# Decoder layer, cross-attention stage: all tiles unrolled, key logits in two PSUM banks and one slot ahead, query logits in one

## The chip, the cores and the metric

The kernel runs on one core of a Trainium2 chip. The core has TensorE (PE, matmuls and transposes), VectorE (DVE), ScalarE (ACT), GpSimd (POOL) and a queue for DMAs (SP). Each engine works through its own list of instructions in order; semaphores are the only tie between them. The metric is device time in microseconds (us) of one execution, lower is better.

## The reference

One decoder layer over 1024 tokens of 512 channels: self-attention with 4-bit weights, then a linear cross-attention, then a ternary-weight feed-forward; each is added to its input and layer-normalised. The change lies in the cross-attention only. Its core, for each of 16 sequences:

```python
qh = jnp.einsum('bcn,oc->bon', q, Wq).reshape(b, HEADS, DIM_HEAD, -1)
kh = jnp.einsum('bcn,oc->bon', k, Wk).reshape(b, HEADS, DIM_HEAD, -1)
vh = jnp.einsum('bcn,oc->bon', v, Wv).reshape(b, HEADS, DIM_HEAD, -1)
qh = jax.nn.softmax(qh, axis=-2) * SCALE
kh = jax.nn.softmax(kh, axis=-1)
context = jnp.einsum('bhdn,bhen->bhde', kh, vh)
out = jnp.einsum('bhde,bhdn->bhen', context, qh)
out = jnp.einsum('bcn,oc->bon', out.reshape(b, HIDDEN, -1), Wo) + bo[None, :, None]
norm = jnp.maximum(jnp.sqrt(jnp.sum(out * out, axis=1, keepdims=True)), 1e-12)
return out / norm * g * np.sqrt(DIM)
```

`q` is the input `x` after the first layer norm, `k` and `v` are the context; each has 64 rows and 512 columns for a sequence. The query softmax runs over the 64 channels of a head, the key softmax over the 512 columns.

## The kernel before

Three stages follow each other: self-attention, the cross stage (`cross_block`), feed-forward (`ffn_block`). The cross stage takes about 265 of the 1083 us. It works on 8 tiles of 128 rows (two sequences each) in 8 **slots** per tile; slot `s` of tile `i` has the number `n = 8 i + s`, and `b = s // 4` says which of the two sequences it belongs to. A slot starts one block of 128 key channels and one block of 128 query columns, and does the later steps of blocks that earlier slots started. Each engine has a function `slot(i, s, n)`, and its instructions come in the order written there:

- PE: key logits `kl` (two matmuls, line 970), query logits `ql` (line 976), context product `gm` of block n-2 (999), transposes `trk` of the key block n-1 (1009), transposes `trp` of the query block n-3 (1016). In slots 2 and 6 also the output matrix `nb` (1028), in slot 3 `attend()` into `ob` (959, 16 fp32 matmuls with their parts), in slot 5 the sums of squares (1040), in slot 0 the spread of the norms (1048).
- DVE: key maximum `k_neg` (1063), reciprocal `q_rcp` of block n-2 (1067), `k_bias` (1071), query maximum `q_max` (1075), the subtraction into `p_q` (1078), the sum `q_sum` of block n-1 (1087), then what slots 2, 6 (`m_sb`), 5 (`ss`, variance), 7 (`rn_wide`, `x2_rows`), 1 and 4 add.
- ACT: copy `p_t` of the transposed query block n-4 (1157), exponential `e_k` of the keys (1165), copies `g_t` and `e_t` (1171, 1177), exponential `p_q` of the queries (1182). Slot 4 adds `o_sb` and `sq` (1190, 1191), slot 5 `scale_context` of the next tile (1138), slots 0 and 6 the high halves of a split of context and input, `cs` and `xs` (1145, 1148).
- POOL: the product `p_q` times `q_rcp` of block n-2 (1225); in slots 1 and 6 the low halves of the split (1213, 1217), in slot 5 `rn` (1238) and `rstd` (1242), in slot 2 the residual sum (1235).

Semaphores that matter here: the key logits of slot n wait for the exponential of slot n-1 (`k_exped`, one PSUM bank), the query logits of slot n for the subtraction of slot n-2 (`q_shifted`, two banks). `q_rcp` is one buffer: the reciprocal in slot n waits until POOL has done the product of slot n-1 (`q_normed`). Tiles 0, 1 and 7 to 9 are written out, tiles 2 to 6 run in a hardware loop (`Fori`), where waits on changing counts need register instructions. Tiles 8 and 9 only drain the pipeline.

Of the kernel before, what the change touches and what calls it, by code (L numbers as in the profile page):

```python
# [829 lines left out]
def cross_block(nc, ins, keep, x1_dram, q_dram):  # L830
# [9 lines left out]
    with ExitStack() as ctx:  # L840
# [37 lines left out]
        kl = ps("kl", [P, D], F32)  # L878
        ql = ps("ql", [P, 2, D], F32)
# [17 lines left out]
        def schedule(eng, slot):  # L897

            def tile(i, slots):
                for s in range(slots):  # L900
                    slot(i, s, i * SLOTS + s)

            tile(0, SLOTS)
            tile(1, SLOTS)
            with eng.Fori(2, TILES - 1) as i:
                tile(i, SLOTS)
            tile(TILES - 1, SLOTS)
            tile(TILES, SLOTS)
            tile(TILES + 1, SLOTS)

        @block.sync
        def _(sp):
# [32 lines left out]
            tile(0, True, False)  # L945
            with sp.Fori(1, TILES - 1) as i:
                tile(i, False, False)
            tile(TILES - 1, False, True)
# [5 lines left out]
        def _(pe):  # L954
            def attend():

                for c in range(NT):
# [4 lines left out]

            def slot(i, s, n):
                b, t = s // NT, s % NT
                seq = 2 * i + b
                if live(n, 0, ALL):
                    pe.wait_ge(m["c_split"], 2 * i + b + 1)
                    reached(pe, m["k_exped"], n)
                    for part, w in enumerate((wqk_hi, wqk_lo)):
                        last = nc.tensor.matmul(kl[:], w[:, 1, t * P:(t + 1) * P], cs[:, b, :],  # L970
                                                start=(part == 0), stop=(part == 1))
                    last.then_inc(m["k_logits"], 1)
                    pe.wait_ge(m["x_split"], 2 * i + b + 1)
                    reached(pe, m["q_shifted"], n - 1)
                    for part, w in enumerate((wqk_hi, wqk_lo)):
                        last = nc.tensor.matmul(ql[:, s % 2, :], xs[:, b, t * P:(t + 1) * P], w[:, 0, :],
                                                start=(part == 0), stop=(part == 1))
# [77 lines left out]
        def _(dve):
            nc.vector.memset(half8[:], -0.5).then_inc(m["half8_set"], 1)

            def slot(i, s, n):
                b, t = s // NT, s % NT
                if live(n, 0, ALL):  # L1060
                    dve.wait_ge(m["k_logits"], n + 1)
                    reached(dve, m["k_biased"], n)
                    nc.vector.tensor_reduce(k_neg[:], kl[:], AX.X, ALU.max, negate=True).then_inc(m["k_maxed"], 1)  # L1063
# [4 lines left out]
                if live(n, 0, ALL):  # L1068
# [4 lines left out]
                    q3 = ql[:, s % 2, :].rearrange("p (h d) -> p h d", h=XH)  # L1073
# [60 lines left out]
        def _(act):  # L1134
# [15 lines left out]
            def slot(i, s, n):  # L1150
# [9 lines left out]
                if live(n, 0, ALL):  # L1160
# [4 lines left out]
                    nc.scalar.activation(e_k[:, s % 2, :], kl[:], ACT.Exp, bias=k_bias[:], scale=k_scale,  # L1165
# [38 lines left out]
        def _(pool):  # L1204
# [16 lines left out]
            def slot(i, s, n):  # L1221
# [329 lines left out]
```

## Time and profile before

| | us |
|---|---|
| median of 3 runs | 1083.22 (1082.75 to 1083.29) |
| profiled execution | 1084.66 |
| its span | 1082.9 |
| busy in the span: PE / DVE / ACT / POOL | 958.1 / 814.9 / 497.8 / 369.8 |
| mean duration in the cross stage: `kl` matmul 0.39, `k_neg` 0.69, `q_max` 0.68, `p_q` on POOL 1.04, `rn` on POOL 1.65 | |

The span is the time from the first to the last recorded instruction. Busy time is an average over three stages with different limits; what bounds the cross stage must be read in its own stretch, from about 640 to 905. In a timeline a row gives the start, the duration, the engine, the line, output and inputs, and in brackets how long the engine had been idle and who ended that. Start to start of two instructions can be shorter than the first one's duration, since neighbours overlap a little.

### The profile page before, as it was taken

The page shows a single profiled execution, that of the slowest core. Times are in us where ns is not written, and L with a number is a line of the kernel's source. Part 1 is how long each engine was busy: PE and PEld are TensorE (multiplying, and loading weights), DVE is VectorE, ACT ScalarE, POOL GpSimd, SP SyncE. Part 2 cuts the span into 40 slices and gives each one's busy share as a digit, 9 for nine tenths or more (in the row PEclk, how much of TensorE's full clock was granted, in tenths as well). Part 3 has the DMA queues.
Part 4 walks back from the last instruction along what each step waited for, and adds up shares of the span by engine and source line. Part 5 has one row for each costly group of instructions (what it writes and reads, how often), then busy time and mean ns, then how long its engine had stood idle before and what let it go on. Part 6 is the DMA issues. An engine that isn't in the chain of part 4 may idle for free. (4 is left out here: it accounts for less than half of the span.)

```text
span 1082.9 us, 24456 instructions
## 1 busy us (share of the span) xinstructions
PE 958.1 (88%) x9131; PEld 624.0 (58%) x9131; DVE 814.9 (75%) x1489; ACT 497.8 (46%) x1332; POOL 369.8 (34%) x355
## 2 busy tenths in 40 slices
PE   2269999998999799999999859999989886999997
PEld 0257666776666577777776525555555554444443
DVE  6478888688888799999999739888888964434434
ACT  2146655433333333343433339778777852420330
POOL 1178888222222222222222225455445531000000
PEclk9989999999999899999999879999999997999999
DMA  9930000133334233232222212122222000001001
GB/s 356 415 148 2 2 2 21 38 102 118 99 99 127 69 100 102 75 105 91 92 82 82 92 51 75 38 69 68 68 68 63 30 31 1 1 1 39 1 1 39
DMA packets 42661, 82.87 MB, mean 77 GB/s; under 512 B 5600, under 2 KB 14176, under 8 KB 42432
## 3 DMA queue, kind: packets, MB, share of 16 engines
q1 hardware_dynamic: 41072, 80.48, 22.1%
q8 instruction: 66, 1.08, 0.4%
q10 hardware_dynamic: 1488, 1.02, 0.4%
q14 instruction: 35, 0.29, 0.1%
HBM read 70.99 MB, written 10.49 MB: 75 GB/s over the span
## 5 line engine op out<-in xcount | busy, mean ns | idle before, releaser
L471 PE MATMUL pj<-keep_xt_hi,keep_weights 128*128 128x128 f16 x2560 | 235.7, 221 | 19.2 <-DVE by_sin L656 15.9
L471 PE MATMUL pj<-keep_xt_lo,keep_weights 128*128 128x128 f16 x1280 | 225.8, 221 | 0.0
L471 PEld LDWEIGHTS pj<-keep_xt_hi,keep_weights 128*128 128x128 f16 x2560 | 198.6, 99 | 45.5 <-DVE by_sin L656 24.1
L763 ACT ACTIVATE probs<-probs,neg_max 128x64 f32<-128x64 f32 x256 | 85.9, 336 | 233.4 <-DVE neg_max L671 233.4
L808 POOL TENSOR_TENSOR rot<-by_cos,by_sin 128x640 f32<-128x640 f32 x64 | 98.8, 1543 | 231.2 <-DVE by_sin L656 231.2
L545 PE MATMUL oacc<-keep_weights,c_hi 128*128 128x512 f16 x512 | 155.4, 386 | 2.5 <-DVE c_lo L688 2.5
L471 PEld LDWEIGHTS pj<-keep_xt_lo,keep_weights 128*128 128x128 f16 x1280 | 126.6, 99 | 0.0
L656 DVE TENSOR_TENSOR by_sin<-pj,keep_sin 64x640 f32<-64x640 f32 x128 | 105.2, 822 | 1.7
L1225 POOL TENSOR_TENSOR p_q<-p_q,q_rcp 128x512 f32<-128x512 f32 x64 | 66.8, 1044 | 98.0 <-DVE q_rcp L1067 96.2
L545 PE MATMUL oacc<-keep_weights,c_lo 128*128 128x512 f16 x256 | 98.7, 385 | 0.0
L545 PEld LDWEIGHTS oacc<-keep_weights,c_hi 128*128 128x128 f16 x512 | 47.1, 99 | 51.4 <-DVE c_lo L688 3.1
L1165 ACT ACTIVATE e_k<-kl,k_bias,keep_xfac 128x512 f32<-128x512 f32 x64 | 50.2, 784 | 33.1 <-DVE k_bias L1071 32.9
L1063 DVE TENSOR_REDUCE k_neg<-kl 128x1 f32<-128x512 f32 x64 | 43.9, 686 | 27.0 <-PE kl L970 26.2
L817 POOL TENSOR_TENSOR probs<-probs,rcp 128x256 f32<-128x256 f32 x64 | 39.3, 614 | 66.2 <-DVE rcp L681 66.2
L1439 POOL TENSOR_TENSOR frstd<-fveps,keep_neg_half 128x1 f32<-128x1 f32 x8 | 4.5, 557 | 164.2 <-DVE fveps L1393 164.2
L688 DVE TENSOR_TENSOR c_lo<-pv,c_hi 128x512 f16<-128x512 f32 x64 | 44.2, 691 | 19.2 <-ACT c_hi L772 19.1
L653 DVE TENSOR_TENSOR by_cos<-pj,keep_cos 128x640 f32<-128x640 f32 x64 | 52.3, 817 | 8.2 <-PE pj L471 7.3
L698 DVE TENSOR_TENSOR qk_lo<-rot,qk_hi 128x640 f16<-128x640 f32 x64 | 57.9, 905 | 0.0
L798 POOL TENSOR_TENSOR keep_weights<-ffn_in,keep_weights 128x512 f16<-128x512 f32 (+1 forms) x42 | 44.6, 1068 | 34.1 <-ACT keep_weights L739 28.4
L1376 DVE SCALAR_TENSOR_TENSOR h<-up_ps,keep_up_s,silu 128x512 f32<-128x512 f32 x32 | 24.0, 750 | 38.9 <-PE up_ps L1316 34.3
L478 PE MATMUL pj<-keep_weights,keep_xt_hi 128*128 128x128 f16 x512 | 52.5, 226 | 0.0
L558 PE MATMUL pv<-probs_t,v_rows 64*128 64x256 f32 x256 | 45.5, 431 | 5.5 <-DVE probs L664 3.6
(218 smaller groups left out, 2342.9 us busy)
## 6 DMA issues: line engine op xcount, KB each, us to landing
ffn_in<-in_ffn_w SPq DMA_DIRECT2D x96, 256.0 KB, 3.0
keep_weights<-in_w_int SPq DMA_DIRECT2D x32, 640.0 KB, 18.7
ternary_scratch<-q_out SPq DMA_DIRECT2D x48, 128.0 KB, 1.8
keep_ffn_q<-ternary_scratch SPq DMA_DIRECT2D x24, 256.0 KB, 4.0
keep_weights<-in_x_rows SPq DMA_DIRECT2D x1, 2048.0 KB, 11.2
x_res<-in_x_rows SPq DMA_DIRECT2D x8, 256.0 KB, 2.7
x_scratch<-keep_x_out SPq DMA_DIRECT2D x8, 256.0 KB, 2.1
ffn_in<-in_c_rows SPq DMA_DIRECT2D x8, 256.0 KB, 2.7
```

What stands on the lines that cost most here:

```text
L471: last = nc.tensor.matmul(pj[:, at:at + HD], w[:, g, k, at:at + HD], xs[:, k * P:(k + 1) * P], start=(k == 0 and part == 0), stop=(k == KT ...
L478: last = nc.tensor.matmul(pj[:, QK:PC], xs[:, k * P:(k + 1) * P], w[:, g, k, QK:PC], start=(k == 0 and part == 0), stop=(k == KT - 1 and p ...
L545: last = nc.tensor.matmul(oacc[:, t % 2, :], cs[:, m % 2, cols], w[:, g, h, PC:WC], start=(g == 0 and h == 0 and part == 0), stop=(g == GR ...
L558: last = nc.tensor.matmul(pv[:, b, 0:HS], v_rows[rows, m % NV, :], probs_t[rows, :], start=True, stop=True)
L653: nc.vector.tensor_tensor(by_cos[:].rearrange("p (h t) -> p h t", h=heads), src, cos[:, None, :].to_broadcast([P, heads, P]), ALU.mult)
L656: last = nc.vector.tensor_tensor(out[a:a + HALF], src[b:b + HALF], sin[b:b + HALF, None, :].to_broadcast([HALF, heads, P]), ALU.mult)
L698: nc.vector.tensor_tensor(qk_lo[:], rot[:], qk_hi[:], ALU.subtract).then_inc(qk_split, 1)
L763: last = nc.scalar.activation(probs[:, cols], probs[:, cols], ACT.Exp, bias=neg_max[:, h:h + 1], accum_out=psum_row[:, h:h + 1])
L798: nc.gpsimd.tensor_tensor(weights[:, g, k, 1, a:b], ring[j % RING][:, 0:b - a], weights[:, g, k, 0, a:b], ALU.subtract).then_inc(lo_done, 1)
L808: nc.gpsimd.tensor_tensor(rot[:].rearrange("p (b h q) -> p h b q", b=2, h=GH + 1), by_cos[:].rearrange("p (h b q) -> p h b q", h=GH + 1, b=2),
L1165: nc.scalar.activation(e_k[:, s % 2, :], kl[:], ACT.Exp, bias=k_bias[:], scale=k_scale, accum_out=z_k[:, b, t:t + 1]).then_inc(m["k_exped" ...
L1225: nc.gpsimd.tensor_tensor(p3, p3, q_rcp[:, :, None].to_broadcast([P, XH, XD]), ALU.mult).then_inc(m["q_normed"], 1)
```

## The change

- The tile loop is written out for every engine, on SP too; the line that wrote `x2_rows` with a register index takes a plain index.
- `kl` gets two PSUM banks and `ql` one. PE issues the key logits of slot n+1 at the start of slot n (the first ones ahead of the schedule). They wait for the exponential of slot n-1, the same one that slot n's key logits waited for. The query logits of slot n now wait for the subtraction of slot n-1.
- Since the first key logits of tile i+1 are now issued in slot 7 of tile i, the split of the next tile moves from slot 6 to slot 5 on ACT and POOL, and `scale_context` from slot 5 to slot 4.

```diff
-        kl = ps("kl", [P, D], F32)
-        ql = ps("ql", [P, 2, D], F32)
+        kl = ps("kl", [P, 2, D], F32)
+        ql = ps("ql", [P, D], F32)
...
-            tile(0, SLOTS)
-            tile(1, SLOTS)
-            with eng.Fori(2, TILES - 1) as i:
+            for i in range(TILES + 2):
                 tile(i, SLOTS)
-            tile(TILES - 1, SLOTS)
-            tile(TILES, SLOTS)
-            tile(TILES + 1, SLOTS)
...
+            def key_logits(n):
+                seq, t, b = n // NT, n % NT, n // NT % 2
+                pe.wait_ge(m["c_split"], seq + 1)
+                reached(pe, m["k_exped"], n - 1)
+                for part, w in enumerate((wqk_hi, wqk_lo)):
+                    last = nc.tensor.matmul(kl[:, n % 2, :], w[:, 1, t * P:(t + 1) * P], cs[:, b, :],
+                                            start=(part == 0), stop=(part == 1))
+                last.then_inc(m["k_logits"], 1)
...
+                if live(n, 0, ALL - 1):
+                    key_logits(n + 1)
                 if live(n, 0, ALL):
-                    pe.wait_ge(m["c_split"], 2 * i + b + 1)
-                    reached(pe, m["k_exped"], n)
+                    pe.wait_ge(m["x_split"], 2 * i + b + 1)
+                    reached(pe, m["q_shifted"], n)
                     for part, w in enumerate((wqk_hi, wqk_lo)):
-                        last = nc.tensor.matmul(kl[:], w[:, 1, t * P:(t + 1) * P], cs[:, b, :],
-                                                start=(part == 0), stop=(part == 1))
-                    last.then_inc(m["k_logits"], 1)
-                    pe.wait_ge(m["x_split"], 2 * i + b + 1)
-                    reached(pe, m["q_shifted"], n - 1)
-                    for part, w in enumerate((wqk_hi, wqk_lo)):
-                        last = nc.tensor.matmul(ql[:, s % 2, :], xs[:, b, t * P:(t + 1) * P], w[:, 0, :],
+                        last = nc.tensor.matmul(ql[:], xs[:, b, t * P:(t + 1) * P], w[:, 0, :],
                                                 start=(part == 0), stop=(part == 1))
...
+            key_logits(0)
             schedule(pe, slot)
...
+                if s == 4 and live(n, 0, ALL - SLOTS):
+                    scale_context(i + 1)
                 if s == 5 and live(n, 0, ALL - SLOTS):
-                    scale_context(i + 1)
-                if s == 6 and live(n, 0, ALL - SLOTS):
                     split(i + 1, 0)
...
-                if s == 6 and live(n, 0, ALL - SLOTS):
+                if s == 5 and live(n, 0, ALL - SLOTS):
                     split(i + 1, 0, n - 1)
```

The first of the last two pieces is ACT's slot, the second POOL's. The places on DVE and ACT that read `kl` and `ql` only change their index.

The line numbers of the changed kernel are one lower than before in this stage (POOL's product is 1224, the low halves 1212 and 1216, `rn` 1237, `rstd` 1241), and the key logits are line 953, the query logits 974. In the rows below the text in brackets names the semaphores that an instruction waits for.

POOL in the loop tile before, from the product of slot 5 to the product of slot 7:

```order
L1225 TENSOR_TENSOR p_q<-p_q,q_rcp 128x512 [waits x_q_inverted]
L1238 TENSOR_TENSOR rn<-ss,half 128x8 [waits x_ss_copied]
L1240 REGISTER_ALU
L1242 TENSOR_TENSOR rstd<-veps,keep_neg_half 128x1 [waits x_y_done,x_chain]
L1223 REGISTER_ALU
L1225 TENSOR_TENSOR p_q<-p_q,q_rcp 128x512 [waits x_q_inverted]
L1212 ISA [waits x_q_normed]
L1213 TENSOR_TENSOR cs<-keep_c_raw,cs 64x512 [waits x_c_hi_done]
L1217 TENSOR_TENSOR xs<-keep_x_raw,xs 64x512 [waits x_x_hi_done,x_c_split]
L1223 REGISTER_ALU [waits x_x_split]
L1225 TENSOR_TENSOR p_q<-p_q,q_rcp 128x512 [waits x_q_inverted]
```

POOL in tile 3 of the changed kernel, from the residual sum of slot 2 on; the three products are those of slots 3 to 5 and the four those of slots 6 and 7 and of the next slots 0 and 1:

```order
L1234 TENSOR_TENSOR z<-y,x_res 128x512 [waits x_y_done,x_xr_in,x_attended]
L1224 TENSOR_TENSOR p_q<-p_q,q_rcp 128x512 [waits x_q_inverted] x3
L1212 TENSOR_TENSOR cs<-keep_c_raw,cs 64x512 [waits x_c_hi_done,x_q_normed]
L1216 TENSOR_TENSOR xs<-keep_x_raw,xs 64x512 [waits x_x_hi_done,x_c_split]
L1237 TENSOR_TENSOR rn<-ss,half 128x8 [waits x_ss_copied,x_x_split]
L1241 TENSOR_TENSOR rstd<-veps,keep_neg_half 128x1 [waits x_y_done,x_chain]
L1224 TENSOR_TENSOR p_q<-p_q,q_rcp 128x512 [waits x_q_inverted] x4
L1212 TENSOR_TENSOR cs<-keep_c_raw,cs 64x512 [waits x_c_hi_done,x_q_normed]
L1216 TENSOR_TENSOR xs<-keep_x_raw,xs 64x512 [waits x_x_hi_done,x_c_split]
```

The low halves `cs` and `xs` stood behind the product of slot 6; they now stand behind the product of slot 5, ahead of `rn`, `rstd` and the product of slot 6.

ACT in the loop tile before, from slot 4's `o_sb` to the `p_t` of slot 6 (the high halves follow only in slot 6):

```order
L1190 ACTIVATE o_sb<-ob,keep_bo 128x512 [waits x_ss_done,x_attended,x_o_done]
L1191 ACTIVATE sq<-ob,keep_bo 128x512
L1157 ACTIVATE p_t<-trp 128x4x128 [waits x_q_turned]
L1161 REGISTER_ALU
L1165 ACTIVATE e_k,z_k<-kl,k_bias,keep_xfac 128x512 [waits x_k_turned,x_k_biased]
L1169 REGISTER_ALU
L1171 ACTIVATE g_t<-gm 128x512 [waits x_m_done,x_g_done]
L1177 ACTIVATE e_t<-trk 128x4x128 [waits x_g_done,x_k_turned]
L1182 ACTIVATE p_q<-p_q,keep_xfac 128x512 [waits x_q_shifted]
L50 REGISTER_ALU
L1138 ACTIVATE keep_c_raw<-keep_c_raw,keep_xfac 128x512 [waits x_c_in]
L1157 ACTIVATE p_t<-trp 128x4x128 [waits x_q_turned]
```

ACT in the changed kernel, the same stretch of tile 2, up to the `p_t` of slot 6:

```order
L1189 ACTIVATE o_sb<-ob,keep_bo 128x512 [waits x_ss_done,x_attended,x_o_done]
L1190 ACTIVATE sq<-ob,keep_bo 128x512
L1137 ACTIVATE keep_c_raw<-keep_c_raw,keep_xfac 128x512 [waits x_c_in]
L1156 ACTIVATE p_t<-trp 128x4x128 [waits x_q_turned]
L1164 ACTIVATE e_k,z_k<-kl,k_bias,keep_xfac 128x512 [waits x_k_turned,x_k_biased]
L1170 ACTIVATE g_t<-gm 128x512 [waits x_m_done,x_g_done]
L1176 ACTIVATE e_t<-trk 128x4x128 [waits x_g_done,x_k_turned]
L1181 ACTIVATE p_q<-p_q,keep_xfac 128x512 [waits x_q_shifted]
L1144 ACTIVATE cs<-keep_c_raw 64x512 [waits x_k_logits,x_c_scaled]
L1147 ACTIVATE xs<-keep_x_raw 64x512 [waits x_q_logits,x_x_in]
L1156 ACTIVATE p_t<-trp 128x4x128 [waits x_q_turned]
```

The scaling of the raw context went from behind slot 5's `p_q` to ahead of slot 5's `p_t`; the high halves `cs` and `xs` took its place, one slot earlier than they were.

PE at the start of the stage before, slots 0 and 1:

```order
L970 MATMUL kl<-cs,keep_wqk_hi 128x512 [waits x_c_split]
L970 MATMUL kl<-cs,keep_wqk_lo 128x512
L976 MATMUL ql<-keep_wqk_hi,xs 128x512 [waits x_x_split]
L976 MATMUL ql<-keep_wqk_lo,xs 128x512
L970 MATMUL kl<-cs,keep_wqk_hi 128x512 [waits x_k_exped,x_c_split]
L970 MATMUL kl<-cs,keep_wqk_lo 128x512
```

PE at the same place in the changed kernel:

```order
L953 MATMUL kl<-cs,keep_wqk_hi 128x512 [waits x_c_split]
L953 MATMUL kl<-cs,keep_wqk_lo 128x512
L953 MATMUL kl<-cs,keep_wqk_hi 128x512 [waits x_c_split]
L953 MATMUL kl<-cs,keep_wqk_lo 128x512
L974 MATMUL ql<-keep_wqk_hi,xs 128x512 [waits x_x_split]
L974 MATMUL ql<-keep_wqk_lo,xs 128x512
L953 MATMUL kl<-cs,keep_wqk_hi 128x512 [waits x_k_exped,x_c_split]
L953 MATMUL kl<-cs,keep_wqk_lo 128x512
```

Two key-logit pairs now stand ahead of the first query pair, and from then on a key pair is always one slot ahead of its query pair.

## Rows read from the trace of the kernel before

**Rows 1.** Windows, 760 to 790: length, busy us (instructions) PE, PEld, DVE, ACT, POOL, PEclk, DMA, GB/s.

```profile
760.00:790.00 30.00, 27.11 (x201) 16.33 (x199) 26.08 (x61) 24.66 (x49) 16.33 (x15) 1.00 0.20 61
```

**Rows 2.** Waits, 640 to 905: engine, output, line, releaser: us in total, times, longest.

```profile
DVE k_neg L1063 <- PE kl L970: 26.2, 13, 4.8
```

**Rows 3.** Timeline: start us, us, engine, line, operation, [idle before, releaser]; DVE, slot 4.

```profile
775.67 0.69 DVE L1063 TENSOR_REDUCE k_neg<-kl 128x1 f32<-128x512 f32 x1 [2.70 <-PE kl L970]
...
776.53 0.68 DVE L1075 TENSOR_REDUCE q_max<-ql 128x8 f32<-128x512 f32 x1
```

**Rows 4.** Timeline, TensorE, slot 3, start of slot 4, and the next tile's slot 3.

```profile
768.87 0.38 PE L970 MATMUL kl<-cs,keep_wqk_hi 128*128 128x512 f16 x1
...
771.44 0.20 PEld L959 LDWEIGHTS ob<-p_t,m_sb 128*64 128x64 f32 x4 [0.17 <-issue]
...
775.02 0.39 PE L970 MATMUL kl<-cs,keep_wqk_hi 128*128 128x512 f16 x1
...
775.47 0.38 PE L976 MATMUL ql<-keep_wqk_hi,xs 128*128 128x512 f16 x1
...
776.58 0.66 PE L1009 MATMUL trk<-keep_ident,e_k 128*128 128x128 f32 x4
...
799.93 0.38 PE L970 MATMUL kl<-cs,keep_wqk_hi 128*128 128x512 f16 x1
```

**Rows 5.** Timeline, ACT, slots 4 to 6, and exp of the next tile's slot 0.

```profile
775.20 0.60 ACT L1157 ACTIVATE p_t<-trp 128x512 f32<-128x512 f32 x1 [2.06 <-PE ob L959]
...
778.05 0.72 ACT L1182 ACTIVATE p_q<-p_q,keep_xfac 128x512 f32<-128x512 f32 x1
...
779.82 0.59 ACT L1157 ACTIVATE p_t<-trp 128x512 f32<-128x512 f32 x1
...
782.62 0.75 ACT L1138 ACTIVATE keep_c_raw<-keep_c_raw,keep_xfac 128x512 f32<-128x512 f32 x1
...
783.24 0.62 ACT L1157 ACTIVATE p_t<-trp 128x512 f32<-128x512 f32 x1
...
785.56 0.64 ACT L1145 ACTIVATE cs<-keep_c_raw 64x512 f16<-64x512 f32 x1
...
791.64 0.78 ACT L1165 ACTIVATE e_k<-kl,k_bias,keep_xfac 128x512 f32<-128x512 f32 x1 [1.59 <-DVE k_bias L1071]
```

**Rows 6.** Timeline, POOL, slots 5 and 6.

```profile
782.26 1.65 POOL L1238 TENSOR_TENSOR rn<-ss,half 128x8 f32<-128x8 f32 x1 [1.23 <-DVE ss L1106]
...
784.39 1.04 POOL L1225 TENSOR_TENSOR p_q<-p_q,q_rcp 128x512 f32<-128x512 f32 x1
...
786.28 1.15 POOL L1213 TENSOR_TENSOR cs<-keep_c_raw,cs 64x512 f16<-64x512 f32 x1 [0.84 <-ACT cs L1145]
...
787.51 1.15 POOL L1217 TENSOR_TENSOR xs<-keep_x_raw,xs 64x512 f16<-64x512 f32 x1
```

**Rows 7.** Timeline, DVE, slot 7 and the start of the next tile.

```profile
787.20 0.20 DVE L1067 RECIPROCAL q_rcp<-q_sum 128x8 f32<-128x8 f32 x1
...
789.32 0.82 DVE L1110 COPY rn_wide<-rn 128x512 f32<-128x512 f32 x1
...
790.52 0.68 DVE L1063 TENSOR_REDUCE k_neg<-kl 128x1 f32<-128x512 f32 x1
...
882.18 0.42 DVE L1110 COPY rn_wide<-rn 128x512 f32<-128x512 f32 x1
```

**Rows 8.** Timeline, DVE, the `k_neg` that opens slot 3 of tiles 1, 2 and 7.

```profile
677.22 0.69 DVE L1063 TENSOR_REDUCE k_neg<-kl 128x1 f32<-128x512 f32 x1
...
707.70 0.69 DVE L1063 TENSOR_REDUCE k_neg<-kl 128x1 f32<-128x512 f32 x1
...
863.03 0.69 DVE L1063 TENSOR_REDUCE k_neg<-kl 128x1 f32<-128x512 f32 x1
```

**Rows 9.** Timeline, DVE, slot 3 of tile 5 and slot 0 of tile 7.

```profile
801.02 0.69 DVE L1063 TENSOR_REDUCE k_neg<-kl 128x1 f32<-128x512 f32 x1
...
852.65 0.68 DVE L1063 TENSOR_REDUCE k_neg<-kl 128x1 f32<-128x512 f32 x1
```

More of the change, by code:

```diff
@@ L944, in _ @@
             sp.dma_start(keep["down_s"][:], ins["down_s"].to_broadcast([P, D])).then_inc(m["tables_in"], 16)
[L945 to L948, printed above, removed]
+            for i in range(TILES):
+                tile(i, i == 0, i == TILES - 1)
             residual_rows(TILES - 1)
@@ L1062, in slot @@
                     reached(dve, m["k_biased"], n)
-                    nc.vector.tensor_reduce(k_neg[:], kl[:], AX.X, ALU.max, negate=True).then_inc(m["k_maxed"], 1)
+                    nc.vector.tensor_reduce(k_neg[:], kl[:, n % 2, :], AX.X, ALU.max, negate=True).then_inc(m["k_maxed"], 1)
                 if live(n, 2, ALL):
@@ L1072, in slot @@
                     dve.wait_ge(m["q_logits"], n + 1)
-                    q3 = ql[:, s % 2, :].rearrange("p (h d) -> p h d", h=XH)
+                    q3 = ql[:].rearrange("p (h d) -> p h d", h=XH)
                     reached(dve, m["q_shifted"], n)
@@ L1127, in slot @@
                     dve.wait_ge(m["rstd_done"], i - 1)
-                    nc.vector.tensor_scalar(x2_rows[:, bass.ds(i - 2, 1), :].rearrange("p t d -> p (t d)"), z[:],
+                    nc.vector.tensor_scalar(x2_rows[:, i - 2, :], z[:],
                                             mv[:, 0:1], rstd[:], ALU.subtract, ALU.mult).then_inc(m["y_done"], 1)
@@ L1164, in slot @@
                         reached(act, m["r_k_done"], 2 * i + b - 1)
-                    nc.scalar.activation(e_k[:, s % 2, :], kl[:], ACT.Exp, bias=k_bias[:], scale=k_scale,
+                    nc.scalar.activation(e_k[:, s % 2, :], kl[:, n % 2, :], ACT.Exp, bias=k_bias[:], scale=k_scale,
                                          accum_out=z_k[:, b, t:t + 1]).then_inc(m["k_exped"], 1)
```

## The prediction

> **What bounds the kernel now.** I read the page first: the cross stage is a stretch in which no engine is full, so its limit is an order of instructions and not one engine. A table by windows says how near the engines are to it: in 30 us in the middle of the stage PE is busy for 27.11, DVE for 26.08, ACT for 24.66 and POOL for 16.33, at PEclk 1.00 [rows 1]. The list of waits then gives DVE's one large idle: `k_neg` waits for `kl` for 26.2 us in 13 waits [rows 2]. The timeline of one tile shows where. In slot 3 PE runs `attend()` for 3.65 us, and only behind it come the key logits of slot 4 at 775.02; DVE has idled for 2.70 us when `k_neg` starts at 775.67 [rows 3, 4]. Attend runs in tiles 1 to 7, so seven such waits make 18.9 of the 26.2 us. Everywhere else in a tile DVE goes from slot to slot with hardly a gap, and the others hang on it or on PE. A tile takes 799.93 - 768.87 = 31.06 us from PE's slot 3 to the next tile's [rows 4].
>
> **What the early key logits save.** The key logits of slot 4 now stand ahead of attend, so DVE's `k_neg`, `q_rcp` and `k_bias` of slot 4 go into the idle time. But the next instruction, `q_max`, needs the query logits of slot 4, and these stay behind attend. In front of them stands a key pair as before, now that of slot 5: PE's work there is the same, `ql` starts at 775.47 [rows 4]. From a `kl` start to the maximum that reads it takes 775.67 - 775.02 = 0.65 us, so `q_max` can start at 775.47 + 0.65 = 776.12 instead of 776.53 [rows 3, 4]. Of 2.70 us the change gives back 0.4. The rest turns into a wait of `q_max` for `ql`.
>
> **The single query bank.** The query logits of slot n now wait for the subtraction of slot n-1. From `k_neg` to `q_max` is 0.86 us, and `q_max` takes 0.68 [rows 3]; the subtraction takes as long again, so it ends 2.3 us after `k_neg`. Before DVE asks for the next `q_max` it has `q_sum`, the next `k_neg`, `q_rcp` and `k_bias` to do, 1.4 us at least by the same rows. PE needs 0.65 us for the pair. I cost the wait at nothing; the cover is about 0.7 us per slot on DVE. Where PE is late already (slots 0 and 1, below) its own margin is only about 0.2 us, which I keep as a rival.
>
> **Unrolling.** Slots 0 to 2 took 863.03 - 852.65 = 10.38 us in the written-out tile 7 and 801.02 - 790.52 = 10.50 in the loop [rows 7, 8, 9]. Scaled to eight slots that is 0.3 us per tile and 1.6 us over five loop tiles at most. The path that I find below goes over ACT, whose stretch is as long in both, so I take 0 and keep 1.6 for the range. More instruction fetches cost nothing in tile 7, so I take none.
>
> **What the moved split costs.** This is the part that decides. I go through tile 4 on the trace's own clock.
>
> - ACT, slot 4. `p_t` waits for attend and starts at 775.20 as before. `e_t` needs the transposes that end at 776.58 + 0.66 = 777.24 [rows 4], so the query exponential can't gain the whole 0.4; half a microsecond behind `e_t` it comes at about 777.75 instead of 778.05, 0.3 earlier [rows 5].
> - The scaling of the context now stands ahead of slot 5's `p_t`. It holds ACT for 783.24 - 782.62 = 0.62 us [rows 5], so `p_t` is at 779.82 - 0.30 + 0.62 = 780.14.
> - The high half `cs` takes the place of the scaling, which came 782.62 - 779.82 = 2.80 us behind `p_t`: 782.94. It was at 785.56 [rows 5].
> - POOL starts its half 786.28 - 785.56 = 0.72 us after that of ACT [rows 5, 6]: 783.66. `cs` and `xs` take 787.51 - 786.28 = 1.23 us each [rows 6]: `rn` starts at 786.12 instead of 782.26. From `rn` over `rstd` to the product of slot 6 are 784.39 - 782.26 = 2.13 us [rows 6]: the product starts at 788.25 instead of 784.39 and ends at 789.29.
> - `q_rcp` has one buffer. DVE's reciprocal of slot 7 waits for that product, and everything behind it on DVE too: `k_bias`, `q_max`, the subtraction. With 0.1 us for the signal it starts at 789.39 instead of 787.20 [rows 7]. Before, the product was done 1.8 us ahead of it.
> - From this reciprocal to the next tile's `k_neg` took 790.52 - 787.20 = 3.32 us. `rn_wide` took 0.82 us beside a POOL product and 0.42 with POOL idle [rows 7]; POOL now does its next product right behind the reciprocal and is idle when `rn_wide` comes 2.1 us later, which saves 0.40. So `k_neg` is at 789.39 + 2.92 = 792.31.
> - `k_bias` and then the key exponential follow 791.64 - 790.52 = 1.12 us later: 793.43. From there to PE's slot 3 it took 799.93 - 791.64 = 8.29 us [rows 4, 5, 7]. That stretch is one of ACT: PE waits in it for the exponentials and for `p_t` behind the split of slot 0, and the change leaves it alone. PE's slot 3 is at 801.72.
>
> The tile now takes 801.72 - 768.87 = 32.85 us, against 31.06. The next tile starts from the same state, since ACT's slot 4 again begins with the end of attend, so the loss repeats.
>
> The Trainium skill (SBUF — State Buffer, section "SBUF: two separate sides") says that VectorE and GpSimd hold a shared pair of ports one at a time, for a whole instruction. By a full block `rn_wide`, which starts 0.5 us ahead of the end of a product, would take 0.5 + 0.42 = 0.9 us; the row has 0.82, somewhat less. By the rule the saving would be 0.5 per tile in place of 0.4, half a microsecond over the stage.
>
> **The sum.** Slot 3 of tile 2 to slot 3 of tile 7 are five tiles, 863.03 - 707.70 = 155.33 us [rows 8]; now 5 x 32.85 = 164.25, so +8.9. From tile 1 to tile 2 it took 707.70 - 677.22 = 30.48 [rows 8]. Tile 1 has `rn` but no `rstd` (2.13 - 1.65 = 0.5 on POOL) and no `x2_rows` (0.5 on DVE): 32.85 - 1.0 = 31.9, so +1.4. Tile 0 has neither attend nor `rn`, and its product of slot 6 is in time: 0. Tile 7 has no split and no scaling and gains 0.3. The sum is +10.0 us on the profiled execution's 1084.66 (its span 1082.9 and 1.8 around it): 1094.7. The median of the runs is 1.4 lower, 1083.2, and I forecast 1093.2.
>
> **The rivals.**
>
> - *A, the forecast:* POOL's queue holds the reciprocal of slot 7. For it: in-order queues, one `q_rcp` buffer, a product that is 3.9 us later on a reciprocal that had 1.8 us to spare. Against it: it hangs on a chain of ten starts, each good to some 0.1 us. 1093.2, on its own 1090 to 1096.
> - *B, POOL is in time after all, and only ACT's new order costs:* `p_t` of slot 6 now has two high halves ahead of it in place of the scaling, 782.94 + 2 x 0.5 = 784.0 instead of 783.24 (each is 0.64 long [rows 5] and overlaps its neighbour), and the transposes, `nb`, `m_sb` and the reciprocal move with it, to 787.9. Then a tile is 787.9 + 3.32 + 1.12 + 8.29 - 768.87 = 31.76: +3.5 over five, +0.5 in the first, -0.3: 1086.9. Against it: POOL would have to be 1.5 us faster than its rows.
> - *C, faster:* both moves are hidden, DVE keeps the 0.4 per tile and the whole of the unrolling: 7 x 0.4 + 1.6 = 4.4, 1078.8. (All of the 2.70 would be 1064.3, but the query logits can't pass attend.) It decides at one place: POOL's product of slot 6 must start by 787.20 - 1.04 - 0.1 = 786.06; my working has 788.25. A split that starts 2.2 us earlier on POOL would do it.
> - *D, no change:* the 0.4 and the unrolling pay for a part of B: within 2 us of 1083.2.
> - *E, the single query bank costs too:* PE waits for the subtraction in slots 0 and 1, where the margin is 0.2 us; with half a microsecond in two slots of seven tiles that is +7 on A, 1100. Against it: a wait of PE there only counts if it outlasts the one for ACT's `p_t`.
>
> **How the numbers follow.** A 0.68, B 0.12, C 0.08, D 0.05, E 0.07. A measurement of this kernel can tell about 0.2%, 2.2 us, from no change. Slower by more: A, B and E, 0.87; within: D, 0.05; faster: C, 0.08. The range goes from just below B to the upper end of A with the unknown margins: 1086 to 1097; C, D and most of E, about 0.19, lie outside.
>
> **What would show it.** In the profile after, the waits must list DVE `q_rcp` on POOL `p_q` in slot 7 of tiles 1 to 6, about 1.5 us each (1.0 in tile 1); `k_neg` on `kl` must be gone but for the start of the stage, and `q_max` must wait for `ql` behind attend in tiles 1 to 7, 2.2 to 2.5 us each. `rn_wide` must be 0.42 in tiles 1 to 6. The tile period must be 32.9 from slot 3 of tile 2 on, and 31 in the last. If `q_rcp` doesn't wait, the POOL step is wrong and the time is B's. If `ql` waits for the subtraction outside slot 4, E has a part. If the period is under 31, the forecast has the wrong sign, and the reason must be seen in when POOL starts its `cs`.

## The result, and the profile after

The changed kernel takes 1093.45 us (median of 4 runs, 1092.86 to 1095.48) against 1082.99 (4 runs, 1082.73 to 1083.29): a ratio of 1.010, 95% interval 1.0082 to 1.0117. It is slower by 10.5 us, where 10.0 were forecast.

| | before | after |
|---|---|---|
| profiled execution | 1084.66 | 1092.86 |
| its span | 1082.9 | 1090.8 |
| first `k_neg` of the cross stage to first `tx` behind it | 263.6 | 275.0 |

The stage starts and ends with these rows, DVE's first `k_neg` and PE's first `tx`. First the kernel before:

```profile
640.81 0.69 DVE L1063 TENSOR_REDUCE k_neg<-kl 128x1 f32<-128x512 f32 x1 [4.84 <-PE kl L970]
...
904.40 1.94 PE L1307 MATMUL tx<-keep_ident,keep_x_rows 128*128 128x128 f32 x8 [4.80 <-PEq L840]
```

Then the changed kernel:

```profile
636.78 0.69 DVE L1062 TENSOR_REDUCE k_neg<-kl 128x1 f32<-128x512 f32 x1 [4.84 <-PE kl L953]
...
911.82 1.94 PE L1306 MATMUL tx<-keep_ident,keep_x_rows 128*128 128x128 f32 x8 [4.80 <-PEq L840]
```

The stage is longer by 11.4 us. The span grew by only 7.9, since the untouched stage ahead of it was 4.0 shorter in this execution. The medians lie between.

The waits of the changed kernel from 640 to 915 (us in total, times, longest) answer to [rows 2]:

```profile
POOL cs L1212 <- ACT cs L1144: 26.6, 8, 4.6
...
DVE q_max L1074 <- PE ql L974: 19.2, 14, 2.4
...
PE trp L1014 <- ACT p_t L1156: 13.8, 18, 1.2
...
DVE q_rcp L1066 <- POOL p_q L1224: 8.5, 7, 1.6
```

`k_neg` no longer waits for `kl` behind attend; its only wait is the 4.84 us at the start of the stage. `q_max` waits for `ql` in its place, and `q_rcp` waits for POOL in tiles 1 to 7; before it did so once, for 0.4 us in tile 7. POOL in turn idles for 26.6 us ahead of `cs`, whose high half ACT writes. POOL thus waits for ACT first and makes DVE wait afterwards. Tile 4 in the timeline (start, duration, idle before and its releaser) shows the chain; it answers to [rows 3 to 7]:

```profile
777.21 0.60 ACT L1156 ACTIVATE p_t<-trp 128x512 f32<-128x512 f32 x1 [1.61 <-PE ob L961]
...
778.11 0.69 DVE L1074 TENSOR_REDUCE q_max<-ql 128x8 f32<-128x512 f32 x1 [1.83 <-PE ql L974]
...
781.53 0.72 ACT L1137 ACTIVATE keep_c_raw<-keep_c_raw,keep_xfac 128x512 f32<-128x512 f32 x1
782.14 0.60 ACT L1156 ACTIVATE p_t<-trp 128x512 f32<-128x512 f32 x1
...
782.88 0.63 PE L1014 MATMUL trp<-keep_ident,p_q 128*128 128x128 f32 x4 [1.16 <-ACT p_t L1156]
...
784.94 0.64 ACT L1144 ACTIVATE cs<-keep_c_raw 64x512 f16<-64x512 f32 x1
...
785.72 1.15 POOL L1212 TENSOR_TENSOR cs<-keep_c_raw,cs 64x512 f16<-64x512 f32 x1 [3.18 <-ACT cs L1144]
...
788.17 1.65 POOL L1237 TENSOR_TENSOR rn<-ss,half 128x8 f32<-128x8 f32 x1
...
790.31 1.04 POOL L1224 TENSOR_TENSOR p_q<-p_q,q_rcp 128x512 f32<-128x512 f32 x1
...
791.45 0.20 DVE L1066 RECIPROCAL q_rcp<-q_sum 128x8 f32<-128x8 f32 x1 [0.57 <-POOL p_q L1224]
...
793.60 0.42 DVE L1109 COPY rn_wide<-rn 128x512 f32<-128x512 f32 x1
```

Counted from the `p_t` that attend releases, `cs` on ACT comes 7.73 us later (784.94 - 777.21), the product of slot 6 13.10, the reciprocal of slot 7 14.24. The forecast had 7.74, 13.05 and 14.19. POOL goes through `cs`, `xs`, `rn`, `rstd` and the product without a gap, so nothing there could be made up. The wait of `q_rcp` was forecast at about 1.5 us in tiles 2 to 6 and 1.0 in tile 1. It is 1.59 to 1.61 in tiles 2, 3, 5 and 6 and 1.09 in tile 1; in tile 4 it is 0.57, since DVE had already waited for `nb` there, behind a fall of the clock (below).

Windows from the `k_neg` of slot 3 to that of the next tile, tiles 1 to 6 (length, then busy us and instructions of PE, PEld, DVE, ACT and POOL, PEclk, DMA, GB/s):

```profile
674.56:706.38 31.82, 28.15 (x210) 17.34 (x212) 25.24 (x57) 24.61 (x49) 15.81 (x14) 1.00 0.08 27
706.38:739.18 32.80, 28.31 (x210) 17.30 (x211) 26.56 (x62) 24.61 (x49) 16.34 (x15) 1.00 0.19 57
739.18:772.52 33.34, 29.93 (x217) 18.93 (x218) 26.65 (x63) 24.81 (x49) 16.31 (x15) 0.95 0.18 57
772.52:804.75 32.23, 29.14 (x202) 17.94 (x204) 26.64 (x63) 24.73 (x49) 16.31 (x15) 0.95 0.18 58
804.75:838.06 33.31, 29.63 (x213) 18.17 (x213) 26.65 (x62) 24.64 (x49) 16.33 (x15) 0.95 0.17 56
838.06:871.26 33.20, 29.80 (x217) 19.02 (x214) 26.66 (x63) 24.80 (x49) 16.30 (x15) 0.95 0.17 57
```

The first is 31.82 long (31.9 forecast), and the five after it have 164.88 together (164.25 forecast). They alternate because PE's granted clock fell for a moment in four of them, which can push the slot 3 that marks the window. The first instruction that hangs on attend is the better mark, `q_max` of slot 4:

```profile
712.52 0.69 DVE L1074 TENSOR_REDUCE q_max<-ql 128x8 f32<-128x512 f32 x1 [2.37 <-PE ql L974]
...
745.32 0.69 DVE L1074 TENSOR_REDUCE q_max<-ql 128x8 f32<-128x512 f32 x1 [2.37 <-PE ql L974]
...
810.89 0.69 DVE L1074 TENSOR_REDUCE q_max<-ql 128x8 f32<-128x512 f32 x1 [2.37 <-PE ql L974]
...
844.06 0.69 DVE L1074 TENSOR_REDUCE q_max<-ql 128x8 f32<-128x512 f32 x1 [2.23 <-PE ql L974]
...
876.84 0.69 DVE L1074 TENSOR_REDUCE q_max<-ql 128x8 f32<-128x512 f32 x1 [1.82 <-PE ql L974]
```

With 778.11 above, the intervals are 32.80, 32.79, 32.78, 33.17 and 32.78. So the tile period is 32.8, and the falls of the clock cost 0.4 in one tile; elsewhere a wait took them up (1.82 or 1.83 in place of 2.37).

### The profile page after: what moved, and what is told of

It is laid out like the page before. It is cut to its first block and busy times, and to the rows that moved or that the text cites. A ratio compares the mean times of both kernels' runs of the same rounds, so it can differ in the third digit from the quotient of the medians.

```text
span 1090.8 us, 24067 instructions
## 1 busy us (share of the span) xinstructions
PE 961.3 (88%) x9131; PEld 627.7 (58%) x9131; DVE 811.6 (74%) x1489; ACT 496.7 (46%) x1332; POOL 369.9 (34%) x355
## 5 line engine op out<-in xcount | busy, mean ns | idle before, releaser
L1074 DVE TENSOR_REDUCE q_max<-ql 128x8 f32<-128x512 f32 x64 | 43.7, 683 | 20.0 <-PE ql L974 19.9
L1014 PE MATMUL trp<-keep_ident,p_q 128*128 128x128 f32 x256 | 40.7, 283 | 19.1 <-ACT p_t L1156 13.8
```

## The experiments

All times are medians, with the kernel before measured beside them. Differences between two experiments go across two sets of runs, and `before` differs by up to 0.6 us between the sets. "Period" is `k_neg` of slot 3 to the next, in a tile at full clock.

**Where the loss sits: POOL's queue, or ACT's.** `product_first` is the changed kernel with POOL's half of the split back behind the product of slot 6. ACT keeps its new order.

```diff
-                if s == 5 and live(n, 0, ALL - SLOTS):
+                if s == 6 and live(n, 0, ALL - SLOTS):
                     split(i + 1, 0, n - 1)
```

> The changed kernel, with POOL's low halves of the next tile's split back behind the product of slot 6; ACT's order stays as changed. Theory (POOL's queue holds the reciprocal of slot 7): the product of slot 6 starts about 3.5 us earlier, the wait of q_rcp for p_q in slot 7 (1.6 us in tiles 2, 3, 5, 6) is gone, a tile takes 31.8 us from slot 3 to slot 3 instead of 33.0, and the time is 1087 (1085 to 1088.5). The key logits of the next tile may wait up to 1 us for c_split in PE's slot 7. Rival (ACT's new order or the single query bank carries the loss): the tile stays at 33 and the time at 1092 to 1094. Second rival (the granted clock, which fell once per tile after the change, carries it): the time depends on whether PEclk is back at 1.00, 1089 or less only if it is.

1085.82 against 1082.93, ratio 1.0021 (1.0009 to 1.0033). Its windows of tiles 2 and 5:

```profile
709.13:740.37 31.24, 27.94 (x210) 17.44 (x212) 26.59 (x62) 24.64 (x49) 16.33 (x15) 1.00 0.18 60
...
802.82:835.08 32.26, 29.53 (x212) 18.64 (x213) 26.63 (x63) 24.74 (x49) 16.33 (x15) 0.95 0.17 58
```

Tiles 3, 4 and 6 have 31.16 to 31.23. POOL's order alone takes 32.8 - 31.2 = 1.6 us per tile, and 7.6 of the 10.5 us. The clock does not explain this: PEclk is 1.00 in tile 2 of both kernels, at 32.80 and 31.24. In the waits `q_rcp` on POOL is back at one of 0.4 us. PE's `kl` now waits for POOL's `cs` in five tiles, 0.3 to 0.8 us each, since the first key logits of the next tile are due a slot early; the 7.9 in this line is the start of the stage, and the kernel before has it too:

```profile
PE kl L953 <- POOL cs L1212: 11.4, 6, 7.9
```

**Is it the one buffer of the reciprocal?** `rcp_two` leaves every order as changed and gives `q_rcp` two buffers.

```diff
-        q_rcp = sb("q_rcp", [P, XH], F32)
+        q_rcp = sb("q_rcp", [P, 2, XH], F32)
...
-                    reached(dve, m["q_normed"], n - 2)
-                    nc.vector.reciprocal(q_rcp[:], q_sum[:]).then_inc(m["q_inverted"], 1)
+                    reached(dve, m["q_normed"], n - 3)
+                    nc.vector.reciprocal(q_rcp[:, n % 2, :], q_sum[:]).then_inc(m["q_inverted"], 1)
...
-                    nc.gpsimd.tensor_tensor(p3, p3, q_rcp[:, :, None].to_broadcast([P, XH, XD]),
+                    nc.gpsimd.tensor_tensor(p3, p3, q_rcp[:, n % 2, :, None].to_broadcast([P, XH, XD]),
```

> The changed kernel, with two buffers for q_rcp, so that DVE's reciprocal of slot 7 needs the product of slot 5 and not that of slot 6; POOL's order stays. Theory, if the loss is DVE's wait for the one buffer: DVE goes on in slot 7, only PE's transposes still wait for the product, and a tile takes 31.8 to 32.3: 1087 to 1090. Rival, the product itself is what everything waits for (PE's transposes of slot 7, then its next key logits): the same length as the changed kernel, 1092 to 1094, with PE waiting for p_q in place of DVE. In both cases rn_wide should take 0.8 us again, since it now meets a product.

1087.98 against 1082.93, ratio 1.0044 (1.0027 to 1.0062), 5.5 us better than the changed kernel; the period is 31.4, under the 31.8 to 32.3 expected. (`rn_wide` takes 0.63 to 0.65 us in four tiles and 0.42 in two, where 0.8 was expected.) No `q_rcp` waits, though POOL's product is as late as before: 4.59 us from `cs` (783.19) to the product (787.78), and two products then run back to back:

```profile
783.19 1.15 POOL L1212 TENSOR_TENSOR cs<-keep_c_raw,cs 64x512 f16<-64x512 f32 x1 [3.18 <-ACT cs L1144]
...
787.78 2.04 POOL L1224 TENSOR_TENSOR p_q<-p_q,q_rcp 128x512 f32<-128x512 f32 x2
```

So the late product does nearly all its harm through the buffer that DVE must not overwrite: 32.8 - 31.4 = 1.4 of the 1.6 us per tile.

**The move by itself.** `move_unrolled` is the kernel before, written out, with only the scaling and the split one slot earlier; `unroll_only` is written out and nothing else.

```diff
-                if s == 5 and live(n, 0, ALL - SLOTS):
+                if s == 4 and live(n, 0, ALL - SLOTS):
                     scale_context(i + 1)
-                if s == 6 and live(n, 0, ALL - SLOTS):
+                if s == 5 and live(n, 0, ALL - SLOTS):
                     split(i + 1, 0)
...
-                if s == 6 and live(n, 0, ALL - SLOTS):
+                if s == 5 and live(n, 0, ALL - SLOTS):
                     split(i + 1, 0, n - 1)
```

> The kernel before, unrolled, with only the moves: scaling in slot 4, split of the next tile in slot 5, on ACT and POOL. kl keeps one bank, ql two, and no logits are issued early. Theory: the whole loss comes from the moves, and the early key logits gave back 0.4 us in seven tiles: 3 us more than the changed kernel, 1094 to 1097, with q_rcp waiting for p_q in slot 7. Rival (the early key logits with the single query bank carry the loss): about the time of before, 1082 to 1085.

1095.51 against 1082.93, ratio 1.0115 (1.0099 to 1.013). Its wait of `q_rcp` on POOL is that of the changed kernel to the digit (8.5 us, 7 times), with `k_neg` still waiting for `kl`:

```profile
DVE k_neg L1056 <- PE kl L963: 28.0, 17, 4.8
...
DVE q_rcp L1060 <- POOL p_q L1218: 8.5, 7, 1.6
```

> The kernel before with the cross stage written out and nothing else. Theory, as predicted: no gain beyond the interval, 0 to -1.6 us, 1081.5 to 1083.2; a tile still takes 31.0 us. Rival (more code to fetch costs): slower by 1 us or more, or a stage that starts later.

1082.09 against 1082.93, ratio 0.9992 (0.9981 to 1.0003): a measurement can't tell it from nothing. The trace can: all five full tiles take 30.83 to 30.85 where the loop had 31.06, a gain of 0.2 each (31.0 was expected).

```profile
734.58:765.41 30.83, 28.21 (x210) 17.40 (x210) 27.10 (x62) 24.73 (x49) 16.34 (x15) 1.00 0.19 61
```

The move thus costs 1095.51 - 1082.09 = 13.4 us, and the new logits give back 2.1 (1095.51 - 1093.45, across two sets of runs, each beside the kernel before at 1082.9).

**ACT's part.** `scale3` is the changed kernel with the scaling another slot earlier, where ACT waits for attend anyway.

```diff
-                if s == 4 and live(n, 0, ALL - SLOTS):
+                if s == 3 and live(n, 0, ALL - SLOTS):
                     scale_context(i + 1)
```

> The changed kernel, with the scaling of the next tile's context one slot earlier on ACT: at the end of slot 3, where ACT waits for attend anyway. Theory (one chain: end of attend, ACT to cs, POOL to the product of slot 6, DVE's reciprocal): the chain is 0.6 us shorter, the wait of q_rcp in slot 7 falls from 1.6 to about 1.0, a tile takes 32.4 instead of 33.0 and the time is 1089 to 1090.5. Rival (ACT is not on the path, POOL's queue alone decides): no change, 1092.5 to 1094.

1090.59 against 1083.07, ratio 1.0065 (1.0049 to 1.0082). This is 2.9 us better than the changed kernel. Tile 1 shows what the step is worth by itself: 31.22 against 31.82, so nearly all of the 0.62 us that the scaling holds ACT ahead of `p_t` is on the path. In tiles 2 to 6 a part is lost again, since in slot 3 the raw rows are not there yet and ACT waits for their DMA until attend has ended:

```profile
ACT keep_c_raw L1137 <- DMA keep_c_raw<-in_c_rows: 11.2, 5, 2.8
```

These tiles take 32.14 to 32.77. The wait of `q_rcp` was expected to fall to about 1.0 and did not (1.6 in tiles 2 to 6, 9.6 us in all). In tile 1 DVE's reciprocal starts 12.24 us behind `q_max` of slot 4 in place of 12.84 and waits 1.10 in place of 1.09: DVE comes to it earlier by as much as POOL does.

**Undo the moves, keep the logits.** `old_split` has scaling and split in their old slots, on both engines.

```diff
-                if s == 4 and live(n, 0, ALL - SLOTS):
+                if s == 5 and live(n, 0, ALL - SLOTS):
                     scale_context(i + 1)
-                if s == 5 and live(n, 0, ALL - SLOTS):
+                if s == 6 and live(n, 0, ALL - SLOTS):
                     split(i + 1, 0)
...
-                if s == 5 and live(n, 0, ALL - SLOTS):
+                if s == 6 and live(n, 0, ALL - SLOTS):
                     split(i + 1, 0, n - 1)
```

> The changed kernel (early key logits, one query bank, unrolled), with the scaling and the split of the next tile back in slots 5 and 6 on ACT and POOL. Theory: q_rcp no longer waits; instead PE's first key logits of the next tile, in slot 7, wait for c_split, which POOL finishes 2 us after PE gets there: a PE wait of 1 to 2 us per tile, of which DVE sees less, as its own queue is behind; tile 31 to 31.7, 1083 to 1087. Rival (the early logits cost by themselves, by the single bank or the clock): 1089 or more.

1088.34 against 1083.07, ratio 1.0048 (1.0033 to 1.0063). Early key logits behind the old split lose as well:

```profile
PE kl L953 <- POOL cs L1212: 14.7, 9, 2.0
```

PE asks for the split context in slot 7 and gets it 2.0 us late, once in each of seven tiles. The period at full clock is 31.3 to 31.4, within the 31 to 31.7 expected, but the time lies above the expected 1083 to 1087: tile 0, from slot 3 to slot 3, took 28.61 us at PEclk 0.94 in the profiled execution. The early logits thus need the split before slot 6. But the slots that the change chose cost more than leaving it there: `old_split` is 5.1 us faster than the changed kernel.

**A slot that has room.** `split3` puts scaling and split, ACT's and POOL's, into slot 3, in which both engines wait for attend or for DVE. The raw rows are fetched first in SP's tile, so that they are there (`scale3` had to wait for them).

```diff
+                if not last:
+                    rows_in(i + 1)
                 if not first:
                     residual_rows(i - 1)
                 context_columns(i, 1)
-                if not last:
-                    rows_in(i + 1)
...
-                if s == 4 and live(n, 0, ALL - SLOTS):
+                if s == 3 and live(n, 0, ALL - SLOTS):
                     scale_context(i + 1)
-                if s == 5 and live(n, 0, ALL - SLOTS):
                     split(i + 1, 0)
...
-                if s == 5 and live(n, 0, ALL - SLOTS):
+                if s == 3 and live(n, 0, ALL - SLOTS):
                     split(i + 1, 0, n - 1)
```

> The changed kernel, with scaling and split of the next tile at the end of slot 3 on ACT and in slot 3 on POOL, where both wait for attend, and with the loads for the next tile ahead of the other loads on SP. Theory: neither ACT nor POOL then delays slots 4 to 6; no wait of q_rcp; q_max still waits 2.3 us behind attend; a tile takes 30.0 to 30.5, 1076 to 1080, faster than before. Rival (PE or DVE is the limit at 31): 1082 to 1084.

1078.11 against 1083.07, ratio 0.9962 (0.9948 to 0.9975): 5.0 us faster than before and 15.3 faster than the changed kernel. All five full tiles have 30.0 to 30.1:

```profile
736.01:766.06 30.05, 27.90 (x210) 17.33 (x212) 26.51 (x62) 24.97 (x49) 16.33 (x15) 1.00 0.21 63
```

POOL then does `cs` and `xs` in the idle time that it has in slot 3, and is free when `ss` comes:

```profile
770.56 1.15 POOL L1211 TENSOR_TENSOR cs<-keep_c_raw,cs 64x512 f16<-64x512 f32 x1 [2.45 <-ACT cs L1144]
...
778.07 1.65 POOL L1236 TENSOR_TENSOR rn<-ss,half 128x8 f32<-128x8 f32 x1 [1.44 <-DVE ss L1105]
```

**What the early key logits are worth.** `split3_old_logits` has the same placement and the written-out tiles, with one `kl` bank, two `ql` banks and the old order of logits (the edit against `split3`, cut to the banks):

```diff
-        kl = ps("kl", [P, 2, D], F32)
-        ql = ps("ql", [P, D], F32)
+        kl = ps("kl", [P, D], F32)
+        ql = ps("ql", [P, 2, D], F32)
```

> The kernel before, unrolled, with scaling, split and loads placed as in split3, but key and query logits as before. It tells what the early key logits are worth once nothing is in their way. Theory: 0.4 us per tile worse than split3, 30.4 to 30.8 per tile, 1078 to 1082. Rival (without the moved split's cost the early logits give the whole wait of 2.7 us): split3 is 15 us or more faster than this one.

1080.53 against 1083.07, ratio 0.9972 (0.9961 to 0.9983). The period is 30.32 in place of 30.05, just under the 30.4 to 30.8 expected:

```profile
737.43:767.74 30.31, 28.04 (x211) 17.40 (x211) 26.66 (x62) 25.03 (x49) 16.31 (x15) 1.00 0.21 62
```

The early key logits and the banks are worth 0.27 per tile, 2.4 us by the medians. The rest of `split3`'s gain, 31.06 - 30.32 = 0.74 per tile and 2.5 us by the medians, comes from the placement of the split, the order of the loads and the written-out loop (0.2, by `unroll_only`) and has nothing to do with the logits.

**Can the rest of the wait be had?** In `split3` DVE still waits 2.4 us for `ql` behind attend. `split3_half` cuts attend in two: two of its four column blocks stay in slot 3, the others come in slot 4 behind the query logits, and ACT's `p_t` goes behind that slot's exponential.

```diff
-            def attend():
+            def attend(half):
...
-                for c in range(NT):
+                for c in range(half * NT // 2, (half + 1) * NT // 2):
...
+                if s == 4 and live(n, SLOTS, ALL):
+                    attend(1).then_inc(m["o_done"], 1)
...
-                    attend().then_inc(m["o_done"], 1)
+                    attend(0)
```

> split3 (1078.1 us, 30.05 per tile), with attend cut in two: the matmuls of the first two channel blocks in slot 3, those of the other two in slot 4 behind the query logits of slot 4; ACT does slot 4's key exponential ahead of p_t. Theory (the query logits are late only because they stand behind all 3.65 us of attend): q_max's wait of 2.4 us in slot 4 falls to about 0.6, PE gets busier, and a tile takes 28.8 to 29.6: 1069 to 1075. Rival (PE is by now the limit, with 28.2 us busy per tile and 2 us of its own waits): the wait moves from q_max to another place and the tile stays at 29.8 or more, 1077 to 1079.

1080.8 against 1083.5, ratio 0.9976 (0.9965 to 0.9988): not faster than `split3`, and above both expected ranges, though the period is that of the rival, 30.05 again. (Tile 0, from slot 3 to slot 3, took 28.99 us at PEclk 0.93; in `split3` it was 27.30 at 1.00.) DVE's wait in slot 4 fell to 0.65 us and came back behind it:

```profile
775.90 0.60 ACT L1157 ACTIVATE p_t<-trp 128x512 f32<-128x512 f32 x1 [0.72 <-PE ob L961]
...
777.66 0.20 DVE L1068 RECIPROCAL q_rcp<-q_sum 128x8 f32<-128x8 f32 x1 [0.50 <-POOL p_q L1232]
...
779.84 0.63 PE L1016 MATMUL trp<-keep_ident,p_q 128*128 128x128 f32 x4 [0.54 <-ACT p_t L1157]
...
781.30 0.17 DVE L1107 TENSOR_SCALAR ss<-nb 128x8 f32<-128x8 f32 x1 [1.12 <-PE nb L1040]
```

DVE's largest idle is therefore not what bounds a tile. The new order did not make PE's work ahead of the transposes `trk` any shorter: they start 6.62 us behind `k_neg` of slot 3 in both kernels (772.68 - 766.06 and 776.16 - 769.54), and behind them come ACT's `e_t`, its list up to `p_t` of slot 5 (9.57 and 9.56 us behind the same `k_neg`) and PE's `trp`. DVE's wait is the slack that this leaves. That this is the path is read from the traces; which link of it would have to shrink next was not tried.

## Why the prediction was right, and where it missed

- **Early key logits, 0.4 given back.** From `k_neg` of slot 3 to `q_max` of slot 4 it takes 745.32 - 739.18 = 6.14 us in tile 3 of the changed kernel. Before, it took 776.53 - 769.96 = 6.57 us in tile 4 [rows 3], by this row:

```profile
769.96 0.69 DVE L1063 TENSOR_REDUCE k_neg<-kl 128x1 f32<-128x512 f32 x1
```

So 0.43 is given back. Of this 0.27 per tile reaches the period, as the pair of `split3` kernels shows. The rest of the wait moved to `q_max`, 1.8 to 2.4 us where 2.2 to 2.5 were forecast.
- **Single query bank, 0.** PE waits for DVE's subtraction once, at the start of the stage, for 0.27 us (its `ql` at 640.06), and in no later slot. Rival E falls.
- **ACT and POOL in slots 4 to 7.** Each start came within 0.06 us of the working, counted from the `p_t` that attend releases. This chain carries the forecast, and `product_first`, `rcp_two` and `move_unrolled` confirm it by experiment. Rival B, POOL in time, was given 31.76 per tile; `product_first`, which is B made real, has 31.2, so B's price was too high by 0.5 us. Its reciprocal of slot 7 was right: 12.68 us behind the `p_t` that attend releases, where B had 787.9 - 775.20 = 12.7. But B kept the old 3.32 us from there to the next `k_neg`, and it is 792.46 - 789.51 = 2.95, since `rn_wide` takes 0.42 there too:

```profile
789.51 0.20 DVE L1066 RECIPROCAL q_rcp<-q_sum 128x8 f32<-128x8 f32 x1
...
792.46 0.68 DVE L1062 TENSOR_REDUCE k_neg<-kl 128x1 f32<-128x512 f32 x1
```

The remaining 0.15 lies between that `k_neg` and the key exponential (0.97 us in place of 1.12).
- **`rn_wide`, 0.40 saved.** It took 0.42 in all of tiles 1 to 6. From the reciprocal of slot 7 to the next `k_neg` it is 2.94 us where 2.92 were forecast.
- **Period 32.85.** Measured 32.8 by `q_max`, and 33.17 in one tile. The sum over five tiles is 164.3 by `q_max` and 164.88 by slot 3, against 164.25.
- **Tile 1, +1.4.** 31.82 - 30.48 = +1.3.
- **Tile 0, cost 0: missed.** From the stage's first `k_neg` to slot 3 of tile 1 it takes 674.56 - 636.78 = 37.78 us, against 677.22 - 640.81 = 36.41: +1.4. I had looked for attend, `rn` and the product of slot 6 there, and neither at the clock nor at what ACT's new order does to PE. Two stretches make the loss.

  The first is the start: `k_neg` of slot 4 comes 14.05 us behind the first `k_neg`, in place of 13.24, so +0.8. PE starts the stage at the lower clock (PEclk 0.50, 1.2 GHz; a logit matmul 0.63 us, eight of `gm` 1.12) and goes over to the higher one (0.38 and 0.66) 11.3 us behind the first `k_neg` in the changed kernel and 8.4 before. These are the first rows at the higher clock, after and before:

```profile
648.04 0.39 PE L953 MATMUL kl<-cs,keep_wqk_lo 128*128 128x512 f16 x1
```

```profile
649.25 0.66 PE L999 MATMUL gm<-e_t,c_t 128*64 128x128 f32 x8
```

  `old_split` has the same PE order at the start and went over after 8.3 us; it takes 13.39. `rcp_two`, the same order again, went over after 2.0 us and takes 11.95. So the key pair that stands ahead costs some 0.15 us, and most of the 0.8 is the time at which the clock rose. That time differs from kernel to kernel, and no run isolates what sets it.

  The second is slot 6, 5.02 us from its `k_neg` to the next in place of 4.34, so +0.7: DVE's `m_sb` waits longer for PE's `nb`, since ACT's two high halves now stand ahead of the `p_t` that PE's transposes wait for. It is the move and not the early key logits. `move_unrolled` has the wait with the old logits, and `old_split`, with the early logits and the old slots, has 0.52 as before. The rows of the changed kernel, of `move_unrolled` and of `old_split`:

```profile
660.48 0.86 DVE L1097 TENSOR_TENSOR m_sb<-nb,r_k 64x256 f32<-64x256 f32 x2 [1.20 <-PE nb L1026]
```

```profile
662.82 0.86 DVE L1091 TENSOR_TENSOR m_sb<-nb,r_k 64x256 f32<-64x256 f32 x2 [1.08 <-PE nb L1021]
```

```profile
661.95 0.86 DVE L1097 TENSOR_TENSOR m_sb<-nb,r_k 64x256 f32<-64x256 f32 x2 [0.52 <-PE nb L1026]
```

- **Tile 7, -0.3.** From slot 3 to `tx` it takes 40.56 us against 41.37, -0.8; but 0.5 of that is the late mark of tile 7 (its `q_max` waited 1.82 and not 2.37), so the size was right.
- **Unrolling, 0: missed, by little.** In `unroll_only` it gives 0.2 per full tile, 0.8 us by the medians, inside the 1.6 kept for the range. The reason given for 0, that the path goes over ACT, thus did not hold in the kernel before. In the changed kernel it can't be seen apart.
- **The clock, not in the sum.** I took PEclk as 1.00 throughout [rows 1]; it was not. In the five tiles that cost 0.4 us, the tile of 33.17. The 0.6 us between the two sums is no cost: it is the mark of tile 7 coming late, and tile 7 is shorter by it.

The stage's +11.4 is thus 1.4 + 1.3 + 9.5 - 0.8, where the forecast had 0 + 1.4 + 8.9 - 0.3 = 10.0. The mechanism and the size per tile were right, and tile 0 is the term that was not. That the median came out at 1093.45 for a forecast of 1093.2 is in part luck: in the profiled executions the stage alone grew by 1.4 us more than forecast, and the medians of the whole program, which differ by 10.5, don't show it. The rest of the program varies by some microseconds between executions.

The Trainium skill (SBUF — State Buffer, section "SBUF: two separate sides") says that GpSimd and a VectorE operation in a two-port mode or with two SBUF inputs lock each other out of a shared pair of ports, and that the one that starts first has it for its whole instruction. The rows agree but for 0.13 us. In `unroll_only` `rn_wide` starts at 784.63 and POOL's product ends at 784.15 + 1.04 = 785.19; a full block gives 0.56 + 0.42 = 0.98, and the row has 0.85. With POOL idle it is 0.42. The rows:

```profile
784.15 1.04 POOL L1218 TENSOR_TENSOR p_q<-p_q,q_rcp 128x512 f32<-128x512 f32 x1
...
784.63 0.85 DVE L1103 COPY rn_wide<-rn 128x512 f32<-128x512 f32 x1
```

## What to carry to other kernels

When a step is moved one slot earlier, write down for each in-order queue what it now stands ahead of, and whether that has a single buffer which another engine must refill: here 3.9 us of delay on a lightly used engine became 1.6 us per tile on the busy one through a buffer of 8 columns. Look for the slot in which the engine idles for another reason: the same work cost 13 us in slots 4 and 5 and nothing in slot 3, once its input was fetched early enough. The longest idle of the busiest engine is not the bound until the path that ends it has been followed; cutting that wait from 2.4 to 0.65 us changed no period.

## What the runs showed of the chip that I had not expected

The granted clock of TensorE fell from 2.4 to 1.2 GHz for a few microseconds in the middle of the stage. In tile 4 this is seen right behind PE's 1.16 us wait at 782.88, shown above:

```profile
784.59 0.62 PE L974 MATMUL ql<-keep_wqk_hi,xs 128*128 128x512 f16 x1
...
785.57 1.12 PE L997 MATMUL gm<-e_t,c_t 128*64 128x128 f32 x8
```

Logit matmuls go from 0.38 to 0.63 us and groups of eight from 0.66 to 1.12, and by 789.10 they are back at 0.38. The granted clock is 0.50 from 786 to 788 and 1.00 from 789.2 to 791. The wait is one that the change made: the scaling stands ahead of the `p_t` that `trp` waits for. It occurs in tiles 1 and 2 too, where the clock held, so it does not decide alone. `unroll_only`, the three `split3` kernels and the kernel before have no PE wait above 0.8 us in tiles 2 to 6, and none of these tiles at less than 1.00. The changed kernel and the five others have waits of 1.1 us or more, and each has one to four of these tiles at 0.95 and the rest at 1.00. Tile 0 goes the same way: it is at 0.93 in `split3_half` and 0.94 in `old_split`, with PE waits of 1.95 and 2.04 us, and at 1.00 in `split3` with one of 1.25. Where nothing else waited such a fall cost 1.0 us (32.26 against 31.24 in `product_first`). That the wait causes the fall is suggested by this and not shown; no run lengthened it by itself.
